# Dealing a mixture-of-experts contraction index to the partitions in runs: weight loads of 4 KB per partition

### What is the reference?

```python
# layer 0: the best of 8 experts for each node. W1[e] is 512x256, W2[e] is 256x512
router_logits = xf @ Wr + br
h = relu(xf @ W1[e] + b1[e]);  oe = h @ W2[e] + b2[e]
# layer 1: 8 of 64 experts for each node, weighted
scores = sigmoid(x2 @ gate_w.T)
h = silu(einsum('ecd,edm->ecm', xb, w1)) * einsum('ecd,edm->ecm', xb, w3)   # w1, w3: 64x512x256
yb = einsum('ecm,emd->ecd', h, w2)                                          # w2: 64x256x512
y = yb.at[flat_e, pos].get(...) * w.reshape(-1)[:, None];  y.reshape(T, K, DIM).sum(1)
```

### What does the change do?

In the weight loads, partition p held rows p, 128 + p, 256 + p and 384 + p of a 512-row matrix (p and 128 + p of a 256-row one). It now holds rows 4p to 4p + 3 (2p and 2p + 1), which are one contiguous piece of 4 KB in HBM and in SBUF. w1 and w3 of a set lie behind each other rather than interleaved. The router weights are loaded in the same order. The normalized rows are written with their features in the matching order, and the hidden rows with theirs, so that TensorE's turns and products are as many as before and of the same sizes.

```diff
+        def wrows(v):
+            return v.rearrange("(p k) o -> p k o", p=128)
+        def by_row(h):
+            return h.rearrange("p (c q) -> p q c", c=2)
...
-            sp.dma_start(routerw, wview(wr)).then_inc(L["router"], 16)
+            sp.dma_start(routerw, wrows(wr)).then_inc(L["router"], 16)
...
                 if m.gated:
-                    w13 = m.wring[:, s, 0:2048].rearrange("p (k c m) -> p k c m", k=KD, c=2)
                     for c, v in enumerate((w1, w3)):
-                        sp.dma_start(w13[:, :, c, :], v[e].rearrange("a (k p) m -> p (a k) m", p=128)
-                                     ).then_inc(m.ew_in[s], 16)
+                        sp.dma_start(m.wring[:, s, c * 1024:(c + 1) * 1024],
+                                     v[e].rearrange("a (p k) m -> p (a k m)", p=128)).then_inc(m.ew_in[s], 16)
                     last, at = w2, 2048
                 else:
-                    sp.dma_start(m.wring[:, s, 0:1024].rearrange("p (k m) -> p k m", k=KD),
-                                 w1e[e].rearrange("a (k p) m -> p (a k) m", p=128)).then_inc(m.ew_in[s], 16)
+                    sp.dma_start(m.wring[:, s, 0:1024],
+                                 w1e[e].rearrange("a (p k) m -> p (a k m)", p=128)).then_inc(m.ew_in[s], 16)
                     last, at = w2e, 1024
-                sp.dma_start(m.wring[:, s, at:at + 1024].rearrange("p (k o) -> p k o", k=2),
-                             last[e].rearrange("a (k p) m -> p (a k) m", p=128)).then_inc(m.ew_in[s], 16)
+                sp.dma_start(m.wring[:, s, at:at + 1024],
+                             last[e].rearrange("a (p k) m -> p (a k m)", p=128)).then_inc(m.ew_in[s], 16)
...
-            sp.dma_start(gwv, wview(gwt)).then_inc(L["gw"], 16)
+            sp.dma_start(gwv, wrows(gwt)).then_inc(L["gw"], 16)
...
-                        nc.scalar.activation(hrb[j], psum[B_H[j]][:, 0:H0], ACT.Relu).then_inc(m.h_made, 1)
+                        nc.scalar.activation(by_row(hrb[j]), psum[B_H[j]][:, 0:H0], ACT.Relu).then_inc(m.h_made, 1)
...
-            def normalize(rows, to):
+            def normalize(rows, to, turned=False):
                 for t in range(NT):
-                    V.tensor_scalar(to[0:NP, t, :], rows[:, t, :], mv[:, t, 0:1], nv[:, 2, t:t + 1],
+                    row, at = rows[:, t, :], to[0:NP, t, :]
+                    if turned:
+                        row, at = row.rearrange("p (q k) -> p k q", k=KD), at.rearrange("p (k q) -> p k q", k=KD)
+                    V.tensor_scalar(at, row, mv[:, t, 0:1], nv[:, 2, t:t + 1],
                                     ALU.subtract, ALU.mult).then_inc(xn_ready, 1)
...
-                        V.tensor_tensor(hrb[j], sgb[j], psum[B_H[j]][:, H1N:2 * H1N], ALU.mult
+                        V.tensor_tensor(by_row(hrb[j]), sgb[j], psum[B_H[j]][:, H1N:2 * H1N], ALU.mult
                                         ).then_inc(m.h_made, 1)
...
-            normalize(X[0:NP], XN)
+            normalize(X[0:NP], XN, turned=True)
...
+                def hidden_weights(e, k):
+                    if not m.gated:
+                        return weights(e, k * H0, H0)
+                    return weights(e, 0, 2048).rearrange("p (c k m) -> p c k m", c=2, k=KD)[:, :, k, :]
...
-                        last = mm(p, xt_[j][:, k * 128:(k + 1) * 128], weights(e, k * m.width, m.width),
+                        last = mm(p, xt_[j][:, k * 128:(k + 1) * 128], hidden_weights(e, k),
```

### What does the profiler show before the change?

How to read it: one execution, slowest core, us unless ns; L and a number is a source line. 1 busy time by engine, 2 the same in 40 slices (tenths; PEclk the granted TensorE clock), 3 DMA queues, 4 the chain that set the end, 5 groups by cost and what they waited for, 6 DMA issues and landing times.

```text
span 1914.6 us, 29176 instructions
## 1 busy us (share of the span) xinstructions
PE 1616.2 (84%) x8229; PEld 924.7 (48%) x8230; DVE 978.0 (51%) x2730; ACT 275.5 (14%) x567; POOL 462.3 (24%) x324
## 2 busy tenths in 40 slices
PE   1899899999996792997998268988899899888986
PEld 0799565654445462545544234444444444444443
DVE  4998311022334565535747755554455555555544
ACT  0012100020001121101000011111111111111111
POOL 0600000000000350003210024444444444444444
PEclk9999889899995796998998579999999999999988
DMA  6000000100105345101001527776677897886664
GB/s 211 15 1 2 23 1 1 44 23 13 53 0 188 99 137 159 37 0 40 1 1 41 204 77 174 200 181 186 171 177 201 218 270 228 239 232 174 175 179 90
DMA packets 139051, 213.83 MB, mean 112 GB/s; under 512 B 10555, under 2 KB 80773, under 8 KB 138803
## 3 DMA queue, kind: packets, MB, share of 16 engines
q1 hardware_dynamic: 111956, 146.49, 22.9%
q0 software_dynamic: 27040, 66.60, 16.6%
HBM read 173.39 MB, written 40.71 MB: 112 GB/s over the span
## 4 chain that ended last, share of the span: by engine, by line
PE 52%; DMA 29%; DVE 7%; issue 7%; SPq 2%; POOL 1%; ACT 1%; POOLq 1%; DVEq 0%
DMA out<-T,W 21%; PE ps L1466 13%; PE ps L1398 7%; DMA T<-layer_norm_rows,W 6%; PE ps L1478 5%; PE ps L1631 5%; PE ps L1566 5%; PE ps L1550 4%; PE ps L1534 1%; PE ps L1445 1%; PE ps L1388 1%; DVE T L940 1%; PE ps L1430 1%; SPq L438 1%; DMA T<-in_x 1%
## 5 line engine op out<-in xcount | busy, mean ns | idle before, releaser
L1550 PE MATMUL ps<-AT,T 128*128 x872 | 393.9, 594 | 0.1
L606 POOL DMA_INDIRECT out<-T,W x108 | 205.3, 1901 | 403.4 <-DMA out<-T,W 239.0
L1550 PEld LDWEIGHTS ps<-AT,T 128*128 128x128 f32 x872 | 158.7, 192 | 157.7 <-issue 157.7
L1566 PE MATMUL ps<-AT,T 128*128 x432 | 224.5, 646 | 0.0
L583 POOL DMA_INDIRECT T<-layer_norm_rows,W x111 | 138.6, 1248 | 182.8 <-DVE W L923 148.7
L903 DVE TENSOR_TENSOR T<-W 125x1280 bf16<-125x1280 bf16 x112 | 167.1, 1492 | 0.1
L1534 PE MATMUL ps<-ident,T 128*128 128x128 f32 x504 | 84.5, 293 | 87.7 <-DMA T<-layer_norm_rows,W 80.8
L938 DVE CAST W<-W 128x1 uint32 x108 | 16.6, 154 | 245.7 <-PE ps L1566 203.1
L1534 PEld LDWEIGHTS ps<-ident,T 128*128 128x128 f32 x504 | 61.6, 148 | 162.6 <-DMA T<-layer_norm_rows,W 126.1
L1466 PE MATMUL ps<-W,XNT 128*125 128x512 f32 x320 | 139.4, 592 | 0.2 <-DVE XNT L1266 0.2
L1398 PE MATMUL ps<-AT,T 125*128 125x500 f16 (+1 forms) x480 | 98.5, 366 | 12.9 <-issue 11.5
(11 more groups left out here) (329 smaller groups left out, 2217.2 us busy)
## 6 DMA issues: line engine op xcount, KB each, us to landing
AT<-in_w SPq DMA_DIRECT2D x192, 512.0 KB
layer_norm_rows<-XN SPq DMA_DIRECT2D x20, 250.0 KB
W<-in_w1e SPq DMA_DIRECT2D x8, 512.0 KB, 4.4
W<-in_w2e SPq DMA_DIRECT2D x8, 512.0 KB, 5.5
T<-in_x SPq DMA_DIRECT2D x10, 250.0 KB
X<-in_x SPq DMA_DIRECT2D x10, 250.0 KB
XN<-expert_rows SPq DMA_DIRECT2D x10, 250.0 KB
out<-X SPq DMA_DIRECT2D x10, 250.0 KB
```

What stands on the lines that cost most here:

```text
L606: nc.gpsimd.indirect_dma_start(out=m.sums, out_offset=bass.IndirectOffsetOnAxis(ap=m.idxs[j], axis=0), in_=ysb[j], in_offset=None, compute ...
L1550: last = mm(p, xt_[j][:, k * 128:(k + 1) * 128], weights(e, k * m.width, m.width), start=(m.gated and k == 0), stop=(k == KD - 1))
L1566: last = mm(psum[B_Y[j]][:, :], htb[j][:, c * 128:(c + 1) * 128], weights(e, KD * m.width + c * D, D), start=(c == 0), stop=(c == 1))
```

### How long did it take before?

| What | Value |
|---|---|
| median time of 3 runs | 1916.14 us |
| span of the profiled execution | 1914.6 us |
| TensorE busy | 1616.2 us (84%) |
| VectorE busy | 978.0 us (51%) |
| GpSimd busy | 462.3 us (24%) |
| chain of waits, by engine | PE 52%, DMA 29%, DVE 7% |
| moved over the span | 213.83 MB in 139051 packets |
| packets under 2 KB | 80773 |

### What happened to the run time?

Run time went up by 0.6%.

The kernel after took 1923.8 us, the median of 20 runs (1912.02 to 1943.38), beside 1912.38 us for the kernel before in 20 runs. The ratio is 1.006, with a 95% interval of [1.0037, 1.0084]: slower by about 11 us, within 1%. Runs of one kernel spread over 1.2 to 1.6%, more than the effect, so one profile against another can't size it; medians of many runs can.

The account below looks back on a forecast made before the run. TensorE, waiting 80.8 us for gathered rows, was taken to bound the loop; 0.09 less DMA share gave 5 us, doubled to 11, with additions counted as small: 1905 us, range 1865 to 1943.

Parts of the forecast that it names:

- What bounds the loop: Second mixture's loop, last 764 us: TensorE waits 80.8 us for gathered rows, gathers issued behind scatters waiting 239.0 us; none for weights.
- A quarter of a weight packet's time is fixed cost: Weight queue: 78352 packets become about 22,700 of 4 KB, so its 36.2% share of DMA engines' time falls by 0.09.
- the 22,700 packets that remain: Weight queue after the change: the same bytes in about 22,700 packets of 4 KB, instead of 78352 packets.
- Load costs 1% of TensorE's time for 0.15 of DMA share: Two 200 us stretches: TensorE busy 177.44 us at share 0.86, 179.12 at 0.71; so 0.09 gives 5 us of 764.
- The two stretches: Two 200 us stretches compared for load: DMA share 0.86 with TensorE busy 177.44 us, 0.71 with 179.12 us.
- the reason for doubling: TensorE's waits for rows come in bursts when weights are in flight, so the 5 us gain is doubled to 11.
- Stepped writes are off the path: Hidden rows' product in the loop: 45.2 us if its time doubled, but VectorE is busy for only 54% of the loop.
- turned normalizations unchanged: Twenty normalizations of 512 elements each, 17 us in all at twice 414 ns; no change expected in them.
- The strongest way to the other side: Gathers and scatters behind 4 KB packets: 1 us each, 0.36 of the time, 108 blocks, 39 us; slower by over 1%: 0.24.

### Why the prediction missed

The forecast was 1905 us, 11 us under the 1916.14 us that three runs of the kernel before had shown. The kernel took 1923.8 us, about 11 us slower than the 1912.38 us before: inside the range of 1865 to 1943 us, but the other way. The range owed that to its width.

The main cause of the outcome is the size of the weight packets. The loop's time hangs on gathers and scatters that share the DMA engines with the weight stream, and the kernel is slower the larger the packets of that stream are. With the short loads put back and the stepped writes kept the kernel took 0.9988 of the time before, [0.9954, 1.0022]. With 4 KB loads it took 1.0032 [0.9999, 1.0064] with plain writes, 1.0074 [1.0041, 1.0107] with the hidden rows read at a step instead of written at one, and 1.006 [1.0037, 1.0084] as changed. With 12 KB loads and plain writes it took 1.0116 [1.0079, 1.0153]. The medians themselves are 1910 to 1914 us with short packets, 1919 to 1924 with 4 KB ones and 1932 with 12 KB ones. That the larger packets act by holding up gathers and scatters is seen at 12 KB only: the slowest scatter landed after 11.2 us instead of 8.3 and the slowest gather after 9.5 instead of 7.9, while the medians stayed at 5.9 and 5.2 us. At 4 KB it is inferred.

- *What bounds the loop: TensorE, which waits for gathered rows, behind scatters that wait for each other; weights matter only through the shared engines.* Right. With an eighth of the weight traffic the kernel took 0.9446 of the time, 106 us less, and TensorE waited 4.6 us for rows instead of 80.8.
- *A quarter of a weight packet's time is fixed cost, so the weights' share of the engines falls by 0.09.* This is the step that failed. It was an estimate with no row behind it, and it left out that the 22,700 packets that remain keep their fixed cost: a quarter would have given 0.064. A packet took 56 ns at 1.2 KB, 165 ns at 3.6 KB and 481 ns at 10.9 KB on average. By these figures that is a line with 44 ns per KB and some 4 ns fixed, 7% of the short packet and not 25%. Over the loop the share fell by 0.02, from 36.7 to 34.7% for the same 94.38 MB. There was nearly nothing to gain.
- *Load costs 1% of TensorE's time for 0.15 of DMA share, by two stretches of the loop; doubled, the gain is 11 us of 80.8.* The slope was far too flat, and the gain did not come. The two stretches differed in their experts too, and both were contended. The run with an eighth of the weights took the weights' share from 0.367 to 0.066 and gave 106 us, an estimated 32 us for 0.09 if it goes in proportion, which nothing between the two shows. The ceiling was too low as well: 106 us came from waits of 80.8, because TensorE's matmuls ran faster too (granted clock 1.00 in the loop instead of 0.96, busy time 651 us instead of 687). That the stalls come in bursts, the reason for doubling, had no row behind it either.
- *Stepped writes are off the path; turned normalizations unchanged.* The first half is right: the product went from 414 to 599 ns, and another 346 ns of VectorE per block left the time at 0.9978 [0.9951, 1.0005]. The second was wrong in size: a normalization that reads every fourth element went from 543 to 734 ns, 3.8 us for twenty. In the total that is not seen. The two stepped accesses together may cost up to about 0.2%, which the runs can't tell from nothing.
- *The strongest way to the other side: row packets wait behind a whole 4 KB packet, 1 us for each gather and scatter while weights are in flight, 39 us.* This had the direction of the measured outcome and its cause, the packet size, and was given as the less likely way; that the forecast set it below the gain is the second thing that failed. Its size was about five times too high: about 8 us in the loop (773.0 against 765.5 on average), 0.07 us a block, and its 39 us took in only one of a block's two row DMAs. A packet of 165 ns instead of 56 would give 8 x 0.11 = 0.87 us if each of eight row packets waited for one more. The typical scatter shows nothing of that: its median landing time was 5.9 us before and 5.8 after. The growth is less than in proportion: from 4 to 12 KB the packet gained 316 ns and the loop another 5 us.

The Trainium skill, "DMA: Bandwidth & Descriptors", section "Queues, rings and completion order", says that a DMA engine goes round the queues that have work at the granularity of a packet. By a packet that page means a group of descriptors, typically 9 to 17, where the profile's packet is one transfer. The rising times with 4 KB and 12 KB agree with turns that grow longer with the transfers; no run here shows the turns themselves, and what a scatter meets inside an engine is inferred.

What stays open: whether the wait is behind the packet in service or in the writes to SBUF behind it, and how much of the step to 12 KB is due to one DMA for a set instead of three or to other addresses in HBM. And the sums of waits in one profile don't carry the 4 KB effect: TensorE waited 79 to 86 us for rows with short packets, 84 to 87 with 4 KB ones and 94 with 12 KB. Only the times of many runs and the run with 12 KB do.

### What carries over to other kernels?

Ahead of making a background stream's packets larger, divide a queue's time by its packets, at two packet sizes, and ask whether there is a fixed cost to save: here, at 1.2 KB, it was 7%. Then ask who shares the engines with it. Where short DMAs that something waits for are on the critical chain, as here, larger packets in a stream that nobody waits for have nothing to give beyond that fixed cost and may cost more; what paid here is less of that stream's traffic while the others are in flight. When an effect is smaller than the spread of single runs, enlarge the suspected cause by a factor of three before reading waits out of one trace, and read the landing times of the DMAs rather than one engine's waits for them, which can move to another engine.

### What did the runs show of the hardware?

- A contiguous run of 12 KB per partition from HBM to SBUF stays one packet (7552 packets for 59 sets of 128 partitions), and larger packets gained little in rate: 21.0 bytes per ns and engine at an average of 1.2 KB, 22.1 at 3.6 KB, 22.7 at 10.9 KB.
- The median scatter of 128 rows landed 5.9 us after its issue beside the full weight stream and 4.9 us beside an eighth of it. With 12 KB packets in the stream the median stayed at 5.9 and the slowest went from 8.3 to 11.2 us.
- A VectorE product of 256 f32 from SBUF and PSUM took 414 ns plain, 415 ns with both inputs read at a step of 8 bytes, and 599 ns when consecutive results went alternately to two places 512 bytes apart. ScalarE's Relu of the same shape went from 383 to 621 ns with that write. A VectorE operation on 512 f32 that reads SBUF at a step of 16 bytes took 734 instead of 543 ns.
- The Trainium skill, "SBUF — State Buffer", section "Door 1: The DMA port swizzle", puts SBUF lines at 16 bytes, with full rate needing two accesses in a row to one line. The 8-byte step for nothing (414 and 415 ns) and the 16-byte step at 1.35 times the time (543 and 734 ns) agree.
- TensorE was granted 0.96 of its full clock in a loop where it was busy for 687 of 767 us, and 1.00 where it was busy for 651 of 654, for the same 2981 matmul records. The products that come soon after each wait for rows went from 646 to 593 ns on average, those later in a block stayed at 594. Taking its waits away gave back more than the waits.
